# A message scatter that adds to a buffer zeroed in layer 2

### Which function is being tuned?

```
m = xW[et, src] * norm[seg]                       # relational layer, three times
x = relu(segment_sum(m, dst) + x @ Wroot + b)
...
Wxh = x @ Wl.T + bl                               # message layer
h   = silu(rbf @ Wf1.T + bf1)
msg = (h @ Wf2.T + bf2) * Wxh[j]                  # j = dst: its rows are near each other
agg = segment_sum(msg, i)                         # i = src: its rows are anywhere
y   = x + agg, then layer norm
```

### What does the change do?

SyncE now zeroes group 625 too, and while it loads the indices of each group of layer 2 it also zeroes one group of the buffer, 0 to 624. GpSimd's ten indirect zeroings, and its waits for them and for the static ones, are gone; SyncE waits at the pass's end for all zeroing. The scatter of the message pass adds to memory instead of overwriting it.

```diff
                         sp.dma_start(blocks[(NSG - 1) * ZB:NSG * ZB, :], zeros[0:ZB, :]).then_inc(static_zeroed, 16)
+                        sp.dma_start(blocks[NG * ZB:(NG + 1) * ZB, :], zeros[0:ZB, :]).then_inc(static_zeroed, 16)
+
+                    group_rows = bucketed.rearrange("(g p r) f -> g p (r f)", p=P, r=C)
 
                     def body(i, first, last):
                         for s in range(SLOTS):
                             if not first:
                                 sp.wait_ge(gathered[s], i * (16 * C))
                             sp.dma_start(idx_ring[:, s, :], idx[:, columns(i, s)]).then_inc(idx_ready[s], 16)
+                            if rank:
+                                sp.dma_start(group_rows[bass.ds(i * SLOTS + s, 1)].rearrange("o p f -> (o p) f"),
+                                             x_flat[:, 0:C * DM]).then_inc(static_zeroed, 16)
                     rounds_of_five(body)(sp)
+                    if rank:
+                        sp.wait_ge(static_zeroed, 16 * (ZB if BK > 2 else 0) + 16 + 16 * (NG + 1))
 
                 @block.gpsimd
                 def _(pool):
-                    if rank:
-                        pool.wait_ge(static_zeroed, 16 * (ZB if BK > 2 else 0) + 16)
-                        for j in range(ZB):
-                            nc.gpsimd.indirect_dma_start(
-                                out=blocks, out_offset=bass.IndirectOffsetOnAxis(ap=zero_idx[:, j:j + 1], axis=0),
-                                in_=zeros[0:BK, :], in_offset=None).then_inc(zeroed, 16)
-                        pool.wait_ge(zeroed, 16 * ZB)
-
...
                                     out=bucketed, in_=msgs[:, s, c, :], in_offset=None,
                                     out_offset=bass.IndirectOffsetOnAxis(ap=slot_ring[:, s, c:c + 1], axis=0),
+                                    compute_op=ALU.add,
                                 ).then_inc(scattered[s], 16)
```

### What did one profiled run look like?

How to read it: one execution, slowest core, us unless ns; L and a number is a source line. 1 busy time by engine, 2 the same in 40 slices (tenths; PEclk the granted TensorE clock), 3 DMA queues, 4 the chain that set the end, 5 groups by cost and what they waited for, 6 DMA issues and landing times. The chain is left out here.

```text
span 24007.6 us, 383475 instructions
## 1 busy us (share of the span) xinstructions
PE 14177.7 (59%) x112674; PEld 11798.9 (49%) x112675; DVE 9769.6 (41%) x27990; ACT 2781.3 (12%) x6312; POOL 12055.1 (50%) x12517
## 2 busy tenths in 40 slices
PE   3278888888854444444446666666655555555576
PEld 1167777777744444444435555555533343343455
DVE  5644444444433333333346666666611111111266
ACT  0011111111110000000000000000011111111100
POOL 0055555555545555555546666666455555555300
PEclk5555555555556666666667777777666666666799
DMA  1000000000010000000021111111122222222233
GB/s 34 0 19 19 19 19 19 19 19 19 19 22 20 20 20 20 20 20 20 20 73 21 21 21 21 21 21 21 24 63 65 65 65 64 64 65 64 73 90 82
DMA packets 1690225, 834.23 MB, mean 35 GB/s; under 512 B 1182464, under 2 KB 1487488, under 8 KB 1687549
## 3 DMA queue, kind: packets, MB, share of 16 engines
q1 hardware_dynamic: 1288859, 404.89, 7.4%
q0 software_dynamic: 401280, 428.31, 7.4%
HBM read 664.94 MB, written 160.65 MB: 34 GB/s over the span
## 5 line engine op out<-in xcount | busy, mean ns | idle before, releaser
L690 POOL DMA_INDIRECT rows<-h_table,idx_ring x9375 | 9011.9, 961 | 8061.5 <-issue 3185.5
L955 POOL DMA_INDIRECT bucketed<-xn,slot_ring x3125 | 3032.4, 970 | 2286.4 <-DVE xn L1068 1377.0
L706 PE MATMUL ps<-xn,rows 128*64 128x96 f32 x37500 | 3310.5, 357 | 194.4 <-DMA rows<-h_table,idx_ring 155.5
L822 DVE TENSOR_SCALAR xn<-iota,shift 60x64 f32<-60x64 f32 x1875 | 489.9, 261 | 6937.1 <-issue 2504.3
L716 PE MATMUL ps<-wpair,xn 128*60 128x64 f32 x30000 | 3188.6, 289 | 43.3 <-issue 42.3
L815 DVE TENSOR_SCALAR xn<-iota,key,norm 128x192 f32<-128x192 f32 x9375 | 2987.2, 384 | 410.6 <-remote 180.3
L716 PEld LDWEIGHTS ps<-wpair,xn 128*60 128x60 f32 x30000 | 3026.4, 198 | 117.7 <-issue 44.1
L706 PEld LDWEIGHTS ps<-xn,rows 128*64 128x64 f32 x37500 | 2795.2, 214 | 507.6 <-issue 351.7
L743 PE MATMUL ps<-xn,ones_b 128*128 128x98 bf16 x6250 | 693.1, 266 | 2743.1 <-DVE filled L858 1397.9
L779 ACT COPY xn<-ps 128x480 f32<-128x480 f32 x1875 | 1048.3, 559 | 8585.7 <-PE ps L706 5951.1
L743 PEld LDWEIGHTS ps<-xn,ones_b 128*128 128x128 bf16 x6250 | 505.9, 131 | 2832.0 <-issue 2824.1
(11 more groups left out here) (207 smaller groups left out, 14511.7 us busy)
## 6 DMA issues: line engine op xcount, KB each, us to landing
rows<-h_table,idx_ring POOLq DMA_INDIRECT x9375
loc_or_attr<-bucketed SPq DMA_DIRECT2D x723, 162.5 KB, 2.2
loc_or_attr<-in_edge_attr_dram SPq DMA_DIRECT2D x625, 160.0 KB
xn<-in_dst_dram SPq DMA_DIRECT2D x625, 96.0 KB
bucketed<-xn,slot_ring POOLq DMA_INDIRECT x3125
xn<-in_dst_dram SPq DMA_DIRECT2D x625, 64.0 KB
idx_ring<-idx SPq DMA_DIRECT2D x1875, 2.5 KB
loc_or_attr<-wxh_table SPq DMA_DIRECT2D x1250, 16.0 KB
```

Of the source, the lines that this page charges most:

```text
L690: nc.gpsimd.indirect_dma_start(out=rows[:, s, c, :], out_offset=None, in_=htab, in_offset=bass.IndirectOffsetOnAxis(ap=idx_ring[:, s, c:c ...
L706: ins = nc.tensor.matmul(ps[h * D:(h + 1) * D, at:at + HALF], rows[:, s, c, :], hot[:, TRIPLE[s], c, h * HALF:(h + 1) * HALF], start=True, ...
L822: nc.vector.tensor_scalar(spread[:, TRIPLE[s], :], iota[0:U, 0:W], shift[:, bass.ds(n, 1)], None, ALU.is_equal).then_inc(spread_ready, 1)
L955: nc.gpsimd.indirect_dma_start(out=bucketed, in_=msgs[:, s, c, :], in_offset=None, out_offset=bass.IndirectOffsetOnAxis(ap=slot_ring[:, s, ...
```

### What were the times without the change?

| | us |
|---|---|
| median of 3 runs (23992.06 to 24005.43) | 24001.14 |
| the profiled execution, its own time | 24009.43 |
| its span | 24007.6 |
| first to last scatter of the message pass, start | 17455.3 to 22569.8 |
| first indirect zeroing of layer 2, start | 12194.98 |

### What did the forecast say?

The prediction took transfers to bound the message stage, and the first gather to hold up layer 2's head. Sum: 24001 - 66 (head) + 20 (stores) + 500 (adding scatters) = 24455 us, range 23910 to 26400.

### Did it help?

The edit cost 2.3% of the run time.

| | before | after |
|---|---|---|
| median us (8 runs each) | 23994.56 (23980.18 to 24005.43) | 24544.8 (24525.47 to 24562.59) |
| span of the profiled run | 24007.6 | 24565.2 |
| SyncE's first zeroing of layer 2 to the first gather | 126.5 | 60.6 |
| first to last scatter start, message pass | 5114.5 | 5810.4 |
| one scatter on GpSimd, median ns | 969 | 1553 |

The ratio is 1.023 (95% interval 1.0219 to 1.0241): the change costs 550 us.

What follows compares the result with a forecast made beforehand.

Steps and rivals of the forecast that it cites:

- Head of layer 2: Start of the layer 2 pass: ten indirect zeroings and their wait go, about 60 us stay for index loads, 66 us saved.
- The 625 added stores in layer 2: Spread over the layer 2 pass: 104 MB of added stores roughly double its still light traffic, costing 20 us.
- The adding scatter: Message stage: adding scatters cost 0.8 us per group, a tenth of the group, 625 x 0.8 = 500 us.
- the DMA engines' extra reads: Message stage: an adding scatter also reads 260 bytes of every row, more DMA work; part of the 500 us.
- GpSimd's longer descriptor writing: Message stage: GpSimd may need longer to write an adding scatter's descriptors; part of the 500 us.
- Transfers are what the stage runs on: Message stage: no engine is full and VectorE waits most for a transfer, 2625.9 of 4000 us, so transfers set it.
- The 8.18 us of a group before: Message stage: a group of five scatters takes 8.2 us, GpSimd busy 4.85 of them; the scatter's rise was added to this.

### Why was the prediction right?

The kernel was forecast slower, at 24455 us, because a scatter that adds would cost the message pass more than the head of layer 2 gives back. It took 24544.8 us for 23994.56 before, 550 us more where 454 were forecast. The main cause is GpSimd's own time for the scatter instruction. An adding scatter occupies it for 1553 ns, an overwriting one for 969. With the step between them, five take 9.3 us for 6.4. Of these 2.9 us a group GpSimd had 1.8 idle, since a group of the message pass took 8.18 us before; the other 1.1 lengthened the pass from 5114.5 to 5810.4 us. With the add alone taken out, the rest of the change left in, the scatters went back to 969 ns, the pass to 5168.1 us and the kernel to 0.9973 of the kernel before.

- Head of layer 2: GpSimd's ten zeroings and their wait would go, and the index loads would queue behind the static zeroing, for 66 us less. It was 65.9 us less (126.5 to 60.6). The mechanism held: the first gather waits for its index load.
- The 625 added stores in layer 2: 20 us were forecast, and the gathers took 16.7 us more, with the DMA share at 0.17 for 0.10.
- The adding scatter: 500 us were forecast, at 0.8 us a group; it was 695.9 us, 1.11 us a group. This term was mis-sized: it was set at a tenth of a group, with no row for what an adding scatter costs. The forecast named the DMA engines' extra reads first and GpSimd's longer descriptor writing second, and only the second is borne out. The engines' share did rise, from 0.26 to 0.48, but with a quarter of the packets taken out by loading a fifth of the edge attributes the pass took 5823.8 us, as long as before that. And with no adding at all, but GpSimd slowed to 11.7 us a group, it took 7552.8 us. Nor do the extra reads show in the profile's count of memory reads, 664.94 MB in both kernels. The Trainium skill, "DMA: Bandwidth & Descriptors", section "SWDGE vs HWDGE vs iDMA", states that a DMA issued from GpSimd has its descriptors built by software on GpSimd, and that accumulating is possible only on that path. The trace agrees as far as it goes: the growth is in the instruction's time on GpSimd, 1553 ns in the shortest and in the median scatter alike and 1.62 us in the first one, with none before it for 204 us, while its packets went from 32 to 144.
- "Transfers are what the stage runs on", read from VectorE's long wait for the `dst` transfer, was not borne out. SyncE issues those loads, a slot's only once its scatters have landed. In the kernel before it was later than that: a slot's first load started 17.2 us (median) after its fifth scatter had, for 3.3 us after the change, and SyncE's issuing of six loads, 5.7 us a group on the mean for 3.5 after, set the pace. After the change SyncE waited for the scatters at every group, so VectorE's wait grew (2625.9 to 3613.5 us of 4000) while GpSimd set the pace.
- Not in the sum at all: layer 1 and what lies ahead of it ended 84.6 us earlier, 74.7 of them in layer 1, whose code the change does not touch. Together the four missed pieces (-84.6 here, +196 on the scatter, -3 on the stores, -5 at the end) make up the 100 us or so by which the forecast was low. That it came this near is luck in part: the scatter's term alone was 196 us too small, and a gain that was not foreseen offset 85 of them. Layer 1, from its first gather to GpSimd's first instruction behind the pass, took 5195.9 us in the kernel before and 5121.2 after. In two other kernels, run when the kernel before took the same 23995 us, it took 5138.2 and 5181.1, also with unchanged code. So it varies with the program; why was not tested.
- The 8.18 us of a group before, against which the forecast counted, are no floor: they were the time that SyncE's issuing took while it was behind. With two of five scatters adding the pass took 4791.3 us, and with all overwriting and GpSimd slowed to 7.7 us a group by small memsets 4843.6 us. GpSimd's time of 9.3 us a group is a loss of 696 us against the pass as it was, and of about 1000 us against what the pass can run at.

### What carries over to other kernels?

The add on a DMA that GpSimd issues was paid in GpSimd's time. For such an option multiply the instruction's new time by its count and set it against the idle time of GpSimd in that stage, before thinking of bandwidth. Here all slots are distinct and the buffer is zeroed whole, so adding and overwriting give the same bytes, and overwriting with the zeroing of the new kernel took 0.27% less than the kernel before. Where a slot is only refilled after the slowest stage has released it, a long wait for its loads does not show that transfers are the limit: look for the engine that has no waits, the one that issues the loads included. Here it was SyncE before the change and GpSimd after it.

### What did the runs show of the hardware?

- An adding indirect scatter of 128 rows of 260 bytes takes GpSimd 1553 ns and makes 144 packets; an overwriting one takes 969 ns and makes 32. Of the 144, 128 carry one row of 260 bytes; of the 32, 16 carry eight rows, 2080 bytes; the other 16 of either have 4 bytes. Next to overwriting ones the adding scatter took about 1.6 us.
- A wait of GpSimd for its own memset cost 0.52 us beyond the memset: the idle time ahead of the next scatter was 0.82 us for 0.30, with memsets of 0.13 and of 0.54 us.
- GpSimd with less to do made the message pass longer: 8.27 us a group with 6.4 us of its own work, 7.88 with 7.0, 7.67 with 7.7. The kernel with useless memsets on GpSimd was 1.3% faster than the kernel before, of which the shorter head of layer 2 is 0.3%. In the slowed kernel SyncE's loads come evenly, six in 3.5 us; in the kernel before, 270 of 625 groups take over 5 us and one takes 12.8, with no wait for a scatter. The stretch is not in the loads alone: of SyncE's 3090 register moves in the pass 521 took over 0.5 us, with a median of 0.03, and after the change none did. What holds SyncE up stays open.
- The same kernel before took 23994.85, 24360.01 and 24441.84 us on three chips, while every comparison within a batch held to a few tenths of a per cent.
